# First-row states summed in a tile on the chip, and index copies made a turn ahead, in the edge stage of a graph attention and FFN kernel

**Profile.** One profiled execution on the slowest core, in us unless ns is written; L12 is line 12 of the kernel. 1 busy time (PEld: TensorE's weight loads), 2 busy tenths in 40 slices (PEclk: granted clock), 3 DMA queues, 4 the chain that ended last, 5 costly groups with the idle time before them and its releaser, 6 DMA issues.

```text
span 3150.6 us, 55660 instructions
## 1 busy us (share of the span) xinstructions
PE 2479.5 (79%) x14688; PEld 1591.6 (51%) x14688; DVE 2200.6 (70%) x6734; ACT 1785.5 (57%) x3557; POOL 1691.0 (54%) x1929
## 2 busy tenths in 40 slices
PE   0475778686776569999999951179999999999998
PEld 0232556465565334444444420046766767667666
DVE  7898888888888548888888845635555555555554
ACT  0597668586686547777677730045454554554543
POOL 2577167374670147777777750055555555555553
PEclk9998889798898879999999975589999999999999
DMA  2101556466565311111111100011111111111111
GB/s 64 34 1 18 198 184 229 159 233 213 176 234 175 138 39 50 55 55 55 53 55 54 42 27 21 0 38 51 47 49 49 49 49 47 50 50 47 48 50 36
DMA packets 155522, 253.81 MB, mean 81 GB/s; under 512 B 59392, under 2 KB 112196, under 8 KB 155466
## 3 DMA queue, kind: packets, MB, share of 16 engines
q1 hardware_dynamic: 87208, 158.45, 14.7%
q0 software_dynamic: 63840, 91.29, 10.9%
q10 hardware_dynamic: 4418, 3.42, 0.4%
HBM read 113.60 MB, written 162.11 MB: 88 GB/s over the span
## 4 chain that ended last, share of the span: by engine, by line
PE 45%; POOL 16%; issue 15%; DVE 13%; ACT 7%; DVEq 3%; POOLq 1%; DMA 0%; ACTq 0%; SPq 0%
PE half L1258 24%; PE sort_ps L1258 8%; POOL space L637 7%; PE half L1087 5%; POOL out L667 3%; POOL norm_t L667 3%; ACT space L831 3%; PE sort_ps L1056 3%; ACT space L806 2%; DVE space L1619 1%; DVE space L1590 1%; PE tp_ps L1267 1%; PE tp_ps L1073 1%; DVE space L1545 1%; ACT space L787 1%
## 5 line engine op out<-in xcount | busy, mean ns | idle before, releaser
L597 POOL DMA_INDIRECT list<-pay_blk,idx_blk x440 | 465.5, 1058 | 191.9 <-issue 98.3
L1087 PE MATMUL half<-wvoe,space 128*128 128x258 f32 x1564 | 457.3, 420 | 137.2 <-ACT space L820 89.5
L1258 PE MATMUL half<-w2s,space 128*128 128x256 f16 x4704 | 536.7, 273 | 0.0
L1258 PEld LDWEIGHTS half<-w2s,space 128*128 128x128 f16 x4704 | 460.3, 98 | 62.4
L1159 PE MATMUL half<-wqkv_s,space 128*128 128x512 f16 (+1 forms) x1956 | 425.3, 354 | 8.9 <-ACT space L884 7.8
L1087 PEld LDWEIGHTS half<-wvoe,space 128*128 128x128 f32 x1564 | 292.1, 208 | 214.3 <-DVE space L1613 90.2
L721 POOL DMA_INDIRECT out<-space x196 | 195.1, 996 | 226.7 <-DVE space L2195 181.9
L996 ACT ACTIVATE space<-half,b1s 128x512 f16<-128x512 f32 x196 | 134.7, 687 | 299.3 <-PE half L1258 291.2
L637 POOL DMA_INDIRECT space<-hx_t,space x224 | 239.4, 1069 | 84.1 <-issue 59.8
L1258 PE MATMUL half<-space,w1s 128*128 128x512 f16 x1176 | 275.3, 385 | 6.6 <-DVE space L2175 3.9
L713 POOL DMA_INDIRECT space<-out,space x196 | 200.2, 1022 | 133.8 <-issue 133.8
(11 more groups left out here) (505 smaller groups left out, 4931.7 us busy)
## 6 DMA issues: line engine op xcount, KB each, us to landing
hx_t<-space SPq DMA_DIRECT2D x78, 650.0 KB
space<-in_x SPq DMA_DIRECT2D x78, 640.0 KB
out<-space SPq DMA_DIRECT2D x78, 640.0 KB
list<-pay_blk,idx_blk POOLq DMA_INDIRECT x440
out<-space POOLq DMA_INDIRECT x308, 2.4
space<-hx_t,space POOLq DMA_INDIRECT x224
space<-out,space POOLq DMA_INDIRECT x196, 2.8
space<-norm_t,space POOLq DMA_INDIRECT x196, 2.4
```

What stands on the lines that cost most here:

```text
L597: pool.indirect_dma_start(lists[k % 2], IDX(ap=idx_blk[0:n, u, c:c + 1], axis=0), pay_blk[0:n, u, c:c + 1], None, bounds_check=list_end, o ...
L1087: pe.matmul(ps, ht[:, u, k, c * P:(c + 1) * P], wvoe[:, c, :], start=(c == 0), stop=False)
L1258: last_ = pe.matmul(ps, lhs(a), rhs(b), start=(n == 0), stop=(n == len(steps) - 1))
```

**Old kernel.**

- median of 3 runs: 3154.76 us (3151.05 to 3157.8)
- profiled execution: 3152.34 us, span 3150.6 us
- busy over the span: PE 79%, DVE 70%, ACT 57%, POOL 54%
- edge stage's loop on GpSimd: gather copies (L644) from 1152.4 to 1817.4 us, 26 of them
- granted TensorE clock in the loop: 0.97 of full speed
- states' store (L653): 27 issues, median 984 ns, 2.1 us from issue to landing
- read of `head_t` behind the loop: 4.06 us of the chain that ended last, from 1877.31 us

**Task.**

```python
def gnn(h, row, col):                      # h = layernorm(x), row = src, col = dst (sorted)
    q = (h @ Wq + bq).reshape(n, 8, 32) * 32 ** -0.5
    k = (h @ Wk + bk).reshape(n, 8, 32)
    v = (h @ Wv + bv).reshape(n, 8, 32)
    s = einsum('ehd,ehd->eh', q[row], k[col])
    m = segment_max(s, row)
    p = exp(s - m[row])
    attn = p / segment_sum(p, row)[row]
    return segment_sum(attn[:, :, None] * v[col], row).reshape(n, 256) @ Wo + bo
x = x + gnn(layernorm(x), src, dst)
# then: the half of the rows with the largest router weights goes through an FFN
x = x + ffn(layernorm(x))
```

**Change tried.** The states are no longer written to `head_t` by an indirect DMA for each batch. `head` becomes a tile of its own, cleared before the loop; `is_head` holds for each batch 1.0 in the partitions whose first row ends in it, and 0.0 elsewhere; VectorE adds `state * is_head` to `head` in every turn, between the row statistics and the last scores. The tiles of the fix after the loop move to the place of `hc`. `head_t`, its zero fill in DRAM and its read are gone. On GpSimd the copies of gather indices and of store indices into their small tiles are issued a turn ahead of the DMAs that use them.

```diff
-    head_t = nc.dram_tensor("head_t", [P, SW], f32, kind="Internal").ap()
...
-        head = hc[:, :, :, :].rearrange("p a b c -> p (a b c)")[:, 0:SW]
-        facc = mid(P, D)
+        head = mid(P, SW)
+        fix = room("fix")
+        fix(P, hc_at)
+        facc = fix(P, D)
...
-            for a, w in ((0, LC), (LC, LC), (2 * LC, SW - 2 * LC)):
-                sp.dma_start(head_t[:, a:a + w], zeros[:, 0:w]).then_inc(prefilled, 16)
...
-            def indices(b, u):
-                pool.wait_ge(e_xr, b + 1)
-                pool.tensor_copy(gidx[:, u, :, :], gi[:, :, ds(b * B + 2 * B, B)]).then_inc(e_idx, 1)
-
-            def keep_heads(i, u):
-                b = i * 2 + u
-                pool.wait_ge(e_v, b * 4 + 4)
-                pool.tensor_copy(hidx[:, 1 - u:2 - u], hi_all[:, ds(b, 1)]).then_inc(e_hidx, 1)
-                pool.wait_ge(e_hidx, b + 1)
-                pool.sem_inc(aside, 1)
-                pool.indirect_dma_start(head_t, IDX(ap=hidx[:, 1 - u:2 - u], axis=0), state[:, 1 - u, :], None,
-                                        bounds_check=heads_end, oob_is_err=False).then_inc(e_sp[1 - u], 16)
...
             with pool.Fori(0, groups) as i:
                 for u in range(2):
                     b = i * 2 + u
-                    indices(b, u)
-                    gather(u, b * 2 + 3)
-                    scatter_from(i, u, b * 2 + 4)
-                    keep_heads(i, u)
-            keep_heads(groups, 0)
+                    v = 1 - u
+                    pool.wait_ge(e_idx, b * 2 + 4)
+                    pool.sem_inc(aside, 1)
+                    pool.wait_ge(e_xr, b + 1)
+                    pool.sem_inc(aside, 1)
+                    gather(u)
+
+                    pool.wait_ge(e_in[v], (i + (u + 1)) * 128)
+                    rows_of(b + 3, v)
+                    pool.wait_ge(e_sc[v], (i + u) * 128 + 16)
+                    stores_of(b + 1, v)
+                    scatter(b, u)
...
-            pool.dma_start(head[:, :], head_t[:, :]).then_inc(x_in, 16)
...
             def e_soft(b, i, u):
-                dve.wait_ge(e_sp[u], i * 16 + 16)
                 dve.wait_ge(e_xr, b + 1)
...
+            dve.memset(head[:, :], 0.0)
...
                     e_rows(1 - u, n, range(2, B))
                     e_scores(n + 4, 1 - u, range(2))
                     e_stats(i, 1 - u)
+
+                    dve.scalar_tensor_tensor(head[:, :], state[:, u, :], is_head[:, ds(b + 1, 1)], head[:, :],
+                                             ALU.mult, ALU.add)
                     e_scores(n + 4, 1 - u, range(2, B))
```

More of the change, by code:

```diff
@@ L232, in gnn_ffn_kernel @@
         hr = mid(P, 2, B, RW)
+        hc_at = taken["mid"]
         hc = mid(P, 2, B, RW)
+        hc_end = taken["mid"]
         cc = mid(P, 2, B, 4)
@@ L268, in gnn_ffn_kernel @@
         sidx = mid(P, 2, B, dt=i32)
-        hidx = mid(P, 2, dt=i32)
-        head = hc[:, :, :, :].rearrange("p a b c -> p (a b c)")[:, 0:SW]
-        facc = mid(P, D)
+        head = mid(P, SW)
+        fix = room("fix")
+        fix(P, hc_at)
+        facc = fix(P, D)
         fdm = head[:, B * D:].rearrange("p (s h k) -> p s h k", s=2, h=HEADS)
[L274 to L287, removed]
+        m_tail = fix(P, HEADS)
+        chain = fix(HEADS, P + 1)
+        r_prev = fix(P, HEADS)
+        m_ref = fix(P, HEADS)
+        maskt = fix(P, P)
+        tails = fix(P, D + HEADS)
+        picked = fix(P, 2, HEADS)
+        fz = fix(P, HEADS)
+        fargs = fix(P, 4, HEADS)
+        fex = fix(P, 4, HEADS)
+        ftot = fix(P, D + HEADS)
+        ftmp = fix(P, D + HEADS)
+        fw = fix(P, HEADS)
+        frec = fix(P, HEADS)
+        assert taken["fix"] <= hc_end
         joint = sb("joint", [P, 8])
@@ L292, in gnn_ffn_kernel @@
         fix_i = sb("fix_i", [P, 4], i32)
-        hi_all = sb("hi_all", [P, LC // B + 2], i32)
+        is_head = sb("is_head", [P, LC // B + 2])
         pick = sb("pick", [P, B])
@@ L423, in gnn_ffn_kernel @@
         e_idx = sem("e_idx")
-        e_hidx = sem("e_hidx")
         e_sc = pair("e_sc")
-        e_sp = pair("e_sp")
         x_in = sem("x_in")
@@ L552, in _ @@
         def _(pool):
-            for k, s in enumerate((*sum(scat, []), *e_sc, e_sp[0], *f_sc)):
+            for k, s in enumerate((*sum(scat, []), *e_sc, *f_sc)):
                 pool.dma_start(opened[:, 8 + k, :], x[0:16, 0:16]).then_inc(s, 16)
@@ L556, in _ @@
             list_end = pool.to_reg(P * LC - 1)
-            heads_end = pool.to_reg(P - 1)
             pool.memset(zeros[:, :], 0.0)
@@ L610, in sort_pass @@
                 pool.dma_start(pay[:, :], lists[k % 2].rearrange("(p c) k -> p (c k)", p=P)).then_inc(list_in, 16)
-            pool.wait_ge(prefilled, 80)
+            pool.wait_ge(prefilled, 32)
             pool.wait_ge(ctl_ready, 2)
@@ L630, in _, with gather @@
             pool.drain().then_inc(e_clear, 1)
-            def gather(u, copies):
-                pool.wait_ge(e_idx, copies)
-                pool.sem_inc(aside, 1)
+            def gather(u):
                 for k in range(B):
@@ L639, in gather, with rows_of, stores_of, scatter @@
                             .then_inc(e_in[u], 16)
-            def indices(b, u):
-                pool.wait_ge(e_xr, b + 1)
-                pool.tensor_copy(gidx[:, u, :, :], gi[:, :, ds(b * B + 2 * B, B)]).then_inc(e_idx, 1)
-            def keep_heads(i, u):
-                b = i * 2 + u
-                pool.wait_ge(e_v, b * 4 + 4)
-                pool.tensor_copy(hidx[:, 1 - u:2 - u], hi_all[:, ds(b, 1)]).then_inc(e_hidx, 1)
-                pool.wait_ge(e_hidx, b + 1)
-                pool.sem_inc(aside, 1)
-                pool.indirect_dma_start(head_t, IDX(ap=hidx[:, 1 - u:2 - u], axis=0), state[:, 1 - u, :], None,
-                                        bounds_check=heads_end, oob_is_err=False).then_inc(e_sp[1 - u], 16)
-            def scatter_from(i, u, copies):
-                b = i * 2 + u
-                pool.wait_ge(e_sc[u], i * 128 + 16)
+            def rows_of(b, u):
+                pool.tensor_copy(gidx[:, u, :, :], gi[:, :, ds(b * B, B)]).then_inc(e_idx, 1)
+            def stores_of(b, u):
                 pool.tensor_copy(sidx[:, u, :], si[:, ds(b * B, B)]).then_inc(e_idx, 1)
-                pool.wait_ge(e_idx, copies)
-                pool.sem_inc(aside, 1)
+            def scatter(b, u):
                 pool.wait_ge(e_u, b + 2)
@@ L671, in _ @@
             for u in range(2):
-                pool.tensor_copy(gidx[:, u, :, :], gi[:, :, u * B:u * B + B]).then_inc(e_idx, 1)
-                gather(u, u + 1)
+                rows_of(u, u)
+            stores_of(0, 0)
+            pool.wait_ge(e_idx, 3)
+            pool.sem_inc(aside, 1)
+            for u in range(2):
+                gather(u)
+            pool.wait_ge(e_in[0], 128)
+            rows_of(2, 0)
             with pool.Fori(0, groups) as i:
@@ L676, in _ @@
                     b = i * 2 + u
-                    indices(b, u)
-                    gather(u, b * 2 + 3)
-                    scatter_from(i, u, b * 2 + 4)
-                    keep_heads(i, u)
-            keep_heads(groups, 0)
+                    v = 1 - u
+                    pool.wait_ge(e_idx, b * 2 + 4)
+                    pool.sem_inc(aside, 1)
+                    pool.wait_ge(e_xr, b + 1)
+                    pool.sem_inc(aside, 1)
+                    gather(u)
+                    pool.wait_ge(e_in[v], (i + (u + 1)) * 128)
[3 more added lines that the diff above has]
+                    scatter(b, u)
+            pool.wait_ge(e_idx, groups * 4 + 4)
+            pool.sem_inc(aside, 1)
+            scatter(groups * 2, 0)
+            pool.wait_ge(e_sc[1], groups * 128 + 16)
+            stores_of(groups * 2 + 1, 1)
+            pool.wait_ge(e_idx, groups * 4 + 5)
+            pool.sem_inc(aside, 1)
+            scatter(groups * 2 + 1, 1)
             for u in range(2):
-                scatter_from(groups, u, groups * 4 + (u + 3))
-            for u in range(2):
-                pool.wait_ge(e_sp[u], groups * 16 + 16)
                 pool.wait_ge(e_in[u], groups * 128 + 128)
@@ L962, in _ @@
             e_sum(groups * 2 + 1, groups, 1)
-            act.wait_ge(x_in, 32)
+            act.wait_ge(x_in, 16)
             act.activation(halves[:, 0, 0, 0, 0, :], hr[:, 0, 0, 0:D], ACT.Copy).then_inc(x_hi, 1)
@@ L1319, in _ @@
             dve.memset(si[:, :], int(FAR))
-            dve.memset(hi_all[:, 0:1], int(FAR))
+            dve.memset(is_head[:, 0:1], 0.0)
             dve.memset(rst[:, :], -BIG)
@@ L1743, in _ @@
             dve.drain()
[L1744 to L1747, removed]
+            dve.tensor_scalar(is_head[:, 1:LC // B + 2], iota[:, 1:LC // B + 2], cvals[:, 6:7], None, ALU.is_equal)
             dve.drain().then_inc(order_ready, 1)
```

**Forecast.** GpSimd bounds the edge stage before the change, VectorE after it at 25.7 us a turn. From 3154.8 us, 24 us (26 turns x 0.9 us) and 5 us at the stage's end come off: 3126 us, range 3108 to 3142.

**After the run.** The edit saved 0.67% of the run time.

| | before | after |
|---|---|---|
| median | 3152.91 us (4 runs) | 3129.61 us (4 runs, 3125.81 to 3132.47) |
| ratio | | 0.9933, 95% interval 0.9913 to 0.9953 |
| profiled execution | 3152.34 us, span 3150.6 us | 3129.92 us, span 3128.2 us |
| VectorE's first edge-stage instruction of a turn, first to last start | 1153.4 to 1819.8 us | 1157.0 to 1800.9 us |
| mean turn (25 intervals) | 26.65 us | 25.76 us |

The kernel is 23.3 us faster by the medians; the forecast was 3126 us.

A forecast was written before the change was run, and what follows sets the result against it.

The forecast's parts named there:

- 3.3 us off GpSimd's turn: Edge stage: dropping the state store, its index copy and wait, and shortening two index waits saves GpSimd 3.3 us a turn.
- 23.4 us: Edge stage: the turn GpSimd alone could reach after the change, from 26.77 us between first gathers before.
- 2.0 us wait for the store to land: Edge stage, VectorE: its wait for the old state store, 39.1 us in 20 turns, goes.
- 1.1 us net for the pass: Edge stage, VectorE: the new 1104-column operation takes 1.25 us, of which some 0.15 us falls into an existing wait.
- 25.7 us: Edge stage: VectorE's turn after the change, 26.65 - 2.0 + 1.1 us, which then bounds the stage.
- 0.15 us of it: Edge stage: some 0.15 us of VectorE's new operation falls into a wait it has for ScalarE.
- The end of the stage: After the edge loop: two short index waits, one store and the read of stored states go, about 5 us.
- 4.06 us read of the stored states: End of the edge stage: this read goes entirely, as part of the about 5 us saved there.
- The sum of 29 us: Whole kernel: 24 us from 26 turns x 0.9 us in the edge stage, plus about 5 us at its end.
- low end: Edge stage: 3108 us if VectorE hides most of the new pass and TensorE's 24.7 us a turn bounds.
- TensorE's 24.7 us a turn: Edge stage: TensorE is busy 123.24 of 133 us, leaving room for VectorE's 25.7 us turn but little more.
- The strongest way to the slow side: Edge stage: pass ahead of last scores holds TensorE and ScalarE; turn grows 0.3 us, about 3162 us; chance of slower 0.03.

**Why the prediction was right.**

**Main cause.** Before the change, GpSimd's instruction stream set the 26.65 us turn of the edge stage; after it VectorE sets a turn of 25.76 us. The 25 turns from the first to the last, 0.90 us less each, are 22.4 us, and the profiled difference is 22.4 us; 3.3 us won behind them and 3.6 us lost ahead of them about cancel. That GpSimd was the bound was shown by making only its index copies a turn ahead, with the store of the states kept: 25.30 us a turn. That VectorE is now the bound was shown by its one new operation, the pass that adds the states to the tile: taken out of the changed kernel it gave 24.59 us a turn and 3105.4 us; made twice it gave 27.22 us a turn and 3165.7 us.

**GpSimd's share.** The prediction took 3.3 us off GpSimd's turn: 2.0 us for the store of the states with its copy, 1.3 us for the two waits behind the index copies. With the copies made ahead alone and the store kept, the turn was 25.30 us, 1.35 us less than before, and the kernel took 3120.7 us. With the store gone, the copies in the turn that uses them and the pass left out, it was 24.93 us, 1.72 us less than before. In the changed kernel GpSimd waits 2.0 us a turn for ScalarE beyond its usual gaps, which leaves 23.7 us of its own, where 23.4 us was forecast; its two index copies last 456 and 524 ns on average there, against 207 and 362 ns before.

**VectorE takes over.** The prediction let VectorE's 2.0 us wait for the store to land go, put 1.1 us net for the pass in its place and came to 25.7 us; measured were 25.76 us. The pass was estimated at 1.25 us from a 1024-column one of 1.22 us; it lasts 1.34 us and delays the next operation by 1.26 us, and the wait for ScalarE that was to take up 0.15 us of it (4.9 us in 20 turns) is gone. The step that carried the forecast was to ask, of a saving of 3.3 us on the engine that sets the pace, how far the next engine lets it through: 0.9 us.

**What was off.** The end of the stage was put at about 5 us; without the last turn's own 0.9 us it won 2.4 us. The mis-sized term is the 4.06 us read of the stored states: the gather issued 1.05 us ahead of it must still land, and from that gather to the next matmul the time fell from 6.07 to 3.57 us, 2.5 us. The sum of 29 us met 22.4 us in the profile: 23.3 us for the 26 turns and 2.4 us for the end, less 3.6 us for a later start of the stage that scatters among kernels with the same code ahead of it. In the prediction's own sums 26 x 0.9 is 23.4 us and not 24. Its low end names a turn of 24.7 us, which by the same sum would be 3099 us and not 3108, and its slow side leaves out the 5 us of the end. TensorE's 24.7 us a turn was taken as the floor; without the pass the turn went to 24.59 us. TensorE was then busy 23.9 us a turn at a granted clock of 1.00, where it had been 24.7 us at 0.97, so the floor read from one stretch was too high.

**What the prediction did not see.** It counted GpSimd's savings as a plain sum, with the length of its instructions unchanged. With the states summed in the tile and the index copies left in the turn that uses them, such a sum gives GpSimd 24.7 us and leaves VectorE's 25.76 us as the turn. The turn was 26.24 us and the kernel took 3144.0 us: a 0.21 us index copy became 1.20 us beside VectorE's pass, and some of the stores became longer too. The same kernel without the pass turned in 24.93 us and took 3104.3 us. So making the copies ahead is not idle in the full change: it won 0.48 us a turn, in the main by keeping GpSimd clear of its own new delay. It does not make the tile pay: the copies made ahead alone gave 25.30 us a turn and 3120.7 us, and both together gave 25.76 us and 3129.6 us. The strongest way to the slow side, a ring of VectorE, TensorE and ScalarE that lengthens the turn behind the pass, did not show: a second pass added 1.46 us a turn, where it put off the next operation by 1.44 us.

**What to carry to other kernels.**

When work moves from the engine that sets the pace to the one behind it, write down the turn of both after the move, and take the larger; here some 3 us off GpSimd's turn bought 0.9 us, since 1.26 us of work went to VectorE, which had 2.0 us of waiting to give. Price the parts of such a change alone: the part that only moved index copies earlier added nothing to any engine and was worth more than the whole, 1.35 us a turn against 0.90 us. When a wait for one transfer goes, look for the transfer beside it that must still land. And read a helper engine's mean duration for each group again after the change, not only its waits: an operation on VectorE can lengthen GpSimd's copies and DMA issues without a wait in the trace.

**What the runs showed of the hardware.**

GpSimd's instructions last longer while VectorE runs operations with two inputs in SBUF. A copy of 128x8 int32 that takes 0.21 us took up to 2.43 us and ended within 0.04 us of the end of a 2.6 us stretch of such operations. Issues of indirect DMAs, 0.97 us at their shortest, took up to 1.93 us beside the 128x1024 subtraction and up to 2.94 us beside the 128x1104 pass and the products behind it. This is from the overlap in the traces and from the pair of kernels with and without the pass (26.24 and 24.93 us a turn). No kernel varied the number of inputs alone, but the traces separate it. In turns 6 to 25 of the traces of both kernels and the five experiments, 319 issues had no `tensor_tensor` or `scalar_tensor_tensor` with both inputs in SBUF beside them; none took over 1.07 us, although 270 of them ran mostly beside other VectorE operations such as the reductions. All 311 issues of over 1.3 us had such an operation beside them for over 0.3 us.

The page "SBUF — State Buffer" of the Trainium skill (section "Who interferes with whom") has the lock between the two engines as one that goes to whichever instruction is first, for the whole instruction, while the other blocks. The copy's end agrees with a later start that blocks. In this trace it was held through three VectorE instructions in a row, from 1575.47 to 1577.90 us, and not only through the one that ran when it began. An issue is not always held so long: in the kernel before, one that met two subtractions in a row (1674.59 to 1676.95 us) ran from 1674.78 to 1676.67 us, so it ended ahead of the second.
